# Nine load slots for row block 0, two second-round banks and re-timed side work in a two-round graph kernel

**Trace summary.** One profiled execution on the slowest core, in us unless ns is written; L12 is line 12 of the kernel. 1 busy time (PEld: TensorE's weight loads), 2 busy tenths in 40 slices (PEclk: granted clock), 3 DMA queues, 4 the chain that ended last, 5 costly groups with the idle time before them and its releaser, 6 DMA issues.

```text
span 990.4 us, 12446 instructions
## 1 busy us (share of the span) xinstructions
PE 924.8 (93%) x4354; PEld 430.4 (43%) x4354; DVE 734.2 (74%) x1257; ACT 630.3 (64%) x908; POOL 0.2 (0%) x4
## 2 busy tenths in 40 slices
PE   2678998999999999999999999999999899999997
PEld 0233444434444444444444444444444444444554
DVE  7878887999999997888877887868778234333454
ACT  6779999898887878788888887685746000000001
POOL 0000000000000000000000000000000000000000
PEclk9999999999999999999999999999999999999999
DMA  9999999999999998999999998988968200000001
GB/s 359 377 402 384 418 396 373 414 403 391 404 383 369 407 353 366 391 396 414 398 419 397 421 391 331 373 358 297 420 231 326 128 1 22 12 22 12 32 22 55
DMA packets 42545, 298.78 MB, mean 302 GB/s; under 512 B 4720, under 2 KB 4976, under 8 KB 7024
## 3 DMA queue, kind: packets, MB, share of 16 engines
q1 hardware_dynamic: 42480, 297.95, 75.3%
HBM read 293.73 MB, written 4.19 MB: 301 GB/s over the span
## 4 chain that ended last, share of the span: by engine, by line
PE 65%; DMA 13%; DVE 10%; ACT 6%; issue 5%; DVEq 0%; SPq 0%; ACTq 0%
PE bank_first L924 23%; PE bank_unit L961 20%; PE bank_both L931 15%; DMA adj_ring<-adj_dram 13%; ACT signs L463 3%; DVE f_ring L623 2%; DVE f_ring L628 2%; PE bank_unit L951 2%; PE bank_again L931 2%; PE bank_z L896 1%; DVE unpacked L583 1%; PE bank_again L951 1%; PE bank_first L951 1%; DVE acc L730 1%; DVE folded L645 1%
## 5 line engine op out<-in xcount | busy, mean ns | idle before, releaser
L924 PE MATMUL bank_first<-f_ring,h_parts 128*128 128x512 fp8e4 x1944 | 503.1, 382 | 53.9 <-DVE h_parts L611 27.8
L623 DVE SCALAR_TENSOR_TENSOR f_ring<-adj_ring,columns 128x2048 fp8e4<-128x2048 f32 x138 | 314.5, 2288 | 22.2 <-DMA adj_ring<-adj_dram 21.1
L924 PEld LDWEIGHTS bank_first<-f_ring,h_parts 128*128 128x128 f16 x1944 | 188.5, 98 | 291.6 <-DVE h_parts L611 31.5
L455 ACT ACTIVATE signs<-adj_ring 128x2048 uint8<-128x2048 uint32 x138 | 263.4, 1910 | 48.5 <-DMA adj_ring<-adj_dram 46.7
L463 ACT ACTIVATE signs<-adj_ring 128x1024 uint8<-128x1024 uint32 x236 | 264.2, 1124 | 27.4 <-DMA adj_ring<-adj_dram 23.9
L931 PE MATMUL bank_both<-f_ring,x_parts 128*128 128x512 fp8e4 x856 | 255.5, 380 | 0.0
L961 PE MATMUL bank_unit<-unpacked,x_parts 128*128 128x512 fp8e4 x1008 | 223.4, 379 | 2.6 <-DVE unpacked L678 2.6
L628 DVE TENSOR_SCALAR f_ring<-adj_ring 128x2048 fp8e4<-128x2048 f32 x125 | 152.2, 1222 | 43.7 <-DMA adj_ring<-adj_dram 40.6
L961 PEld LDWEIGHTS bank_unit<-unpacked,x_parts 128*128 128x128 f16 x1008 | 98.5, 98 | 118.1 <-issue 2.7
L678 DVE TENSOR_SCALAR unpacked<-packed 128x256 uint32<-128x256 uint32 (+1 forms) x348 | 63.4, 253 | 101.2 <-PE bank_unit L961 101.1
L931 PEld LDWEIGHTS bank_both<-f_ring,x_parts 128*128 128x128 f16 x856 | 83.9, 98 | 101.7 <-issue 1.1
(11 more groups left out here) (65 smaller groups left out, 311.2 us busy)
## 6 DMA issues: line engine op xcount, KB each, us to landing
adj_ring<-adj_dram SPq DMA_DIRECT2D x272, 1024.0 KB, 7.5
acc<-x_dram SPq DMA_DIRECT2D x4, 1024.0 KB, 9.9
adj_ring<-x_dram SPq DMA_DIRECT2D x1, 4096.0 KB, 13.4
out_dram<-adj_ring SPq DMA_DIRECT2D x16, 256.0 KB, 2.0
w_sb<-w_dram SPq DMA_DIRECT2D x1, 64.0 KB, 18.4
b_sb<-b_dram SPq DMA_DIRECT2D x1, 64.0 KB, 20.3
```

Of the source, the lines that this page charges most:

```text
L455: nc.scalar.activation(signs[:, SCALAR_TOOK[i] % 2, :], words, ACT.Sign, accum_out=filled_direct[:, k:k + 1]).then_inc(scalar_took, 1)
L623: nc.vector.scalar_tensor_tensor(out=to, in0=word, scalar=1.0, in1=code.broadcast_to([P, CHUNK]), op0=ALU.is_equal, op1=ALU.mult, saturate ...
L924: last = nc.tensor.matmul(bank_first[v.row % 2][:, :], part[:, v.c * TPC + t, :], adj_tile, start=i == FIRST_OF[v.row] and t == 0 and part ...
```

**Starting point.**

| what | value |
|---|---|
| three runs | 989.61, 993.75, 996.52 us; median 993.75 us |
| profiled execution | 992.3 us, its span 990.4 us |
| TensorE (PE) busy | 924.8 us (93%), 4354 matmuls recorded |
| VectorE (DVE) busy | 734.2 us (74%) |
| ScalarE (ACT) busy | 630.3 us (64%) |
| read from HBM, written | 293.73 MB, 4.19 MB |
| granted TensorE clock, mean | 0.995 of full speed |

**Task.**

```python
def _L0_gnn_ref(x, adj, W, b):          # x 8192x128, adj 8192x8192 of zeros and ones (about 16 ones a row)
    neigh1 = adj @ x
    x1 = swish(neigh1 @ W + b)
    neigh2 = adj @ x1
    x2 = swish(neigh2 @ W + b)
    return x2
h = maximum(layernorm(x), 0.0)
return x + _L0_gnn_ref(h, adj, W, b)    # all f32
```

**Change tried.**

- Five f32 ring slots instead of four, four fp8 slots instead of eight. While row block 0 is loaded there are four more f32 slots, laid over the buffer of x1, which is empty then: nine in all.
- Two banks for `bank_both` (by the parity of the row) instead of one, so that a row's second-round sums wait for those of two rows earlier instead of one. The bank for this is one of the two "again" banks, of which only one was used for sums.
- The low part of piece 0 of h is made after the first take, and the others at other places of phase 0.
- Row 0: column group 1 (chunks 2 and 3) is no longer packed, but loaded again in phase 11. The six "count" loads of phases 9 to 11 become four, at the end, after row 15.
- x1 of row 0: its sum is copied and multiplied by W ahead of the first visit of phase 1. The side visits begin after three own visits of row 1 instead of six.
- 18 early units with 23 chunks of work instead of 19 with 19; some have moved from phases 4 to 6 to phases 8 to 10. Two units are unpacked for the tail ahead of the bias of row 15, and the sum of the "again" bank is taken behind it. The last two rows of the tail change places.

```diff
-SLOTS = 4
-F8_SLOTS = 8
+SLOTS = 5
+F8_SLOTS = 4
+G_SLOTS = 4
+MORE_SLOTS = 4
...
-FIRST_GROUPS = {0: (2, 3, 4, 5, 6)}
-AGAIN_AT = {9: [(0, 0, "count")], 10: [(0, 1, "count"), (0, 2, "count")],
-            11: [(0, 3, "count"), (0, 14, "count"), (0, 15, "count")],
+SIDES_FROM = 3
+FIRST_GROUPS = {0: (1, 2, 3, 4, 5, 6)}
+AGAIN_AT = {11: [(0, 2, "again"), (0, 3, "again")],
             12: [(0, 4, "again"), (0, 5, "again"), (0, 6, "again")],
...
-MADE_BY_SCALAR = (9, 10, 11)
-
-EARLY_UNITS = [(2, 5, 0, 0), (2, 11, 0, 1), (2, 14, 1, 1),
-               (3, 11, 0, 2), (3, 14, 1, 2), (4, 3, 2, 2),
-               (4, 11, 0, 3), (4, 14, 1, 3), (5, 3, 2, 3), (5, 6, 3, 3),
-               (5, 11, 1, 4), (5, 14, 2, 4), (6, 3, 3, 4), (6, 6, 4, 4),
-               (6, 11, 1, 5), (6, 14, 2, 5), (7, 3, 3, 5), (7, 6, 4, 5), (7, 9, 5, 5)]
+END_COUNTS = [(0, c, "count") for c in (0, 1, 14, 15)]
+MADE_BY_SCALAR = (9, 11, 13)
+
+EARLY_UNITS = [(2, 10, 0, (0, 1)), (2, 14, 1, (1,)), (3, 11, 1, (2,)), (3, 14, 2, (2,)),
+               (4, 11, 1, (3,)), (4, 14, 2, (3,)), (5, 3, 3, (3,)), (5, 11, 1, (4,)), (5, 14, 2, (4,)),
+               (6, 3, 3, (4,)), (6, 11, 1, (5,)), (6, 14, 2, (5,)), (7, 3, 3, (5,)), (7, 7, 4, (4, 5)),
+               (8, 3, 5, (5,)), (8, 11, 2, (6, 7)), (9, 5, 3, (6, 7)), (10, 5, 4, (6, 7))]
 UNPACK_LEAD = 2
-
-VECTOR_LOW_BEFORE = {12: (3, 4, 5, 6), 15: (7,)}
-
-TAIL_ROWS = (2, 3, 4, 5, 6, 7, 1, 8, 14, 9, 0, 10, 11, 12, 13, 15)
+FIRST_OF_ROW_0 = [u[2] for u in EARLY_UNITS].index(0)
+
+SCALES_AFTER = {1: 1, 3: 2, 5: 3}
+VARIANCES_AFTER = {1: 2, 3: 3}
+LOW_AFTER = {0: (0,), 3: (1, 2), 4: (3,), 6: (4,), 8: (5,), 10: (6,), 13: (7,)}
+
+TAIL_ROWS = (2, 3, 4, 5, 6, 7, 1, 8, 14, 9, 0, 10, 11, 12, 15, 13)
...
-    return {"neigh": 0, "z": 1, "bias": 3, "swish": 3, "low": 5} if phase == 1 else \
-        {"neigh": 1, "z": 2, "bias": 5, "swish": 5, "low": 8}
+    if phase in (1, RB):
+        return {"neigh": -1, "z": -1, "bias": 0, "swish": 0, "low": 1}
+    return {"neigh": 1, "z": 2, "bias": 5, "swish": 5, "low": 8}
...
+LOAD_SLOT = [i % (SLOTS + MORE_SLOTS) if i < CH else i % SLOTS for i in range(len(VISITS))]
+SLOT_BEFORE = [max((j for j in range(i) if LOAD_SLOT[j] == LOAD_SLOT[i]), default=None) for i in range(len(VISITS))]
+LOADED = [16 * LOAD_SLOT[:i + 1].count(LOAD_SLOT[i]) for i in range(len(VISITS))]
...
-            bank_both = pb("bank_both")
+            bank_both = [pb(f"bank_both{i}") for i in range(2)]
...
+        more_ring = x1_parts[:, :, :, :].rearrange("p a t u -> p (a t u)").bitcast(f32)
+
+        def loaded(i):
+            s = LOAD_SLOT[i]
+            return ring[:, s, :] if s < SLOTS else more_ring[:, (s - SLOTS) * CHUNK:(s - SLOTS + 1) * CHUNK]
...
-                if v.kind == "both" and i == BOTH_OF[v.row][0] and v.row > 1:
-
-                    pe.wait_ge(both_taken, v.row - 1)
+                if v.kind == "both" and i == BOTH_OF[v.row][0] and v.row > 2:
+
+                    pe.wait_ge(both_taken, v.row - 2)
...
             tail_unpack(0)
+            tail_unpack(1)
             bias_x1(RB - 1)
-            tail_unpack(1)
             low_x1(RB - 1)
+            ve.wait_ge(visit_used, USED[AGAIN_OF[-1]])
+            ve.wait_ge(unit_added, EARLY)
+            nc.vector.scalar_tensor_tensor(out=acc[:, 0, :], in0=bank_again[:, :], scalar=UNSCALE, in1=acc[:, 0, :],
+                                           op0=ALU.mult, op1=ALU.add).then_inc(again_added, 1)
```

More of the change, by code:

```diff
@@ L97, in phase_visits @@
         return [(0, c, kind_of(0, c)) for c in range(CH)]
+    if row == RB:
+        return END_COUNTS
     runs = [[c for c in (2 * g, 2 * g + 1) if c >= row] for g in range(row // 2, GR)]
@@ L102, in phase_visits @@
         sides = [(n, 0, "side") for n in SIDE_ROWS]
-        mixed = order[:6]
-        for k in range(max(len(order) - 6, len(sides))):
-            mixed += sides[k:k + 1] + order[6 + k:7 + k]
+        mixed = order[:SIDES_FROM]
+        for k in range(max(len(order) - SIDES_FROM, len(sides))):
+            mixed += sides[k:k + 1] + order[SIDES_FROM + k:SIDES_FROM + 1 + k]
         return mixed + [(1, 0, "both")]
@@ L111, in phase_visits @@
     return [v for _, _, _, vs in sorted(placed) for v in vs]
-VISITS = [Visit(n, at, *v) for n in range(RB) for at, v in enumerate(phase_visits(n))]
+VISITS = [Visit(n, at, *v) for n in range(RB + 1) for at, v in enumerate(phase_visits(n))]
 INDEX = {(v.row, v.c, v.kind): i for i, v in enumerate(VISITS)}
@@ L136 @@
 BOTH_OF = {n: [i for i, v in enumerate(VISITS) if v.row == n and v.kind == "both"] for n in range(RB)}
-AGAIN_OF = {n: [i for i, v in enumerate(VISITS) if v.row == n and v.kind == "again"] for n in FIRST_GROUPS}
+AGAIN_OF = [i for i, v in enumerate(VISITS) if v.kind == "again"]
+LOAD_SLOT = [i % (SLOTS + MORE_SLOTS) if i < CH else i % SLOTS for i in range(len(VISITS))]
+SLOT_BEFORE = [max((j for j in range(i) if LOAD_SLOT[j] == LOAD_SLOT[i]), default=None) for i in range(len(VISITS))]
+LOADED = [16 * LOAD_SLOT[:i + 1].count(LOAD_SLOT[i]) for i in range(len(VISITS))]
 SIDES = [i for i, v in enumerate(VISITS) if v.kind == "side"]
-PHASE_END = {n: max(i for i, v in enumerate(VISITS) if v.phase == n) for n in range(RB)}
 def packed_groups(row):
@@ L171 @@
 EARLY = len(EARLY_UNITS)
-EARLY_PARTS = {(row, c) for _, _, row, c in EARLY_UNITS}
+EARLY_PARTS = {(row, c) for _, _, row, chunks in EARLY_UNITS for c in chunks}
 def tail_groups(row):
@@ L205, in graph_block @@
         ring = sb("adj_ring", [P, SLOTS, CHUNK], f32)
-        x_all = ring[:, :, :].rearrange("p s (t u) -> p (s t) u", u=U)
+        x_all = ring[:, 0:G_SLOTS, :].rearrange("p s (t u) -> p (s t) u", u=U)
         f8ring = sb("f8_ring", [P, F8_SLOTS, CHUNK], f8)
@@ L247, in graph_block @@
         bank_z = pb("bank_z")
-        bank_both = pb("bank_both")
+        bank_both = [pb(f"bank_both{i}") for i in range(2)]
         bank_unit = [pb(f"bank_unit{i}") for i in range(2)]
-        bank_again = [pb(f"bank_again{i}") for i in range(2)]
-        bank_flag = bank_again[1]
+        bank_again = pb("bank_again")
+        bank_flag = bank_again
         x_loaded = [sem(f"x_loaded{i}") for i in range(X_LOADS)]
         w_loaded = sem("w_loaded")
-        chunk_loaded = [sem(f"chunk_loaded{i}") for i in range(SLOTS)]
+        chunk_loaded = [sem(f"chunk_loaded{i}") for i in range(SLOTS + MORE_SLOTS)]
         vector_took = sem("vector_took")
@@ L300, in graph_block @@
         g_h_ready = sem("g_h_ready")
-        g_chunk_loaded = [sem(f"g_chunk_loaded{i}") for i in range(SLOTS)]
+        g_chunk_loaded = [sem(f"g_chunk_loaded{i}") for i in range(G_SLOTS)]
         g_chunk_used = sem("g_chunk_used")
@@ L344, in _ @@
                     sp.dma_start(b_sb[:, :], b.partition_broadcast(P)).then_inc(w_loaded, 16)
[L345 to L350, removed]
+                before = SLOT_BEFORE[i]
+                if before is not None:
+                    sp.wait_ge(vector_took, VECTOR_TOOK[before])
+                    if SCALAR_TOOK[before]:
+                        sp.wait_ge(scalar_took, SCALAR_TOOK[before])
+                sp.dma_start(loaded(i), adj[v.row, v.c]).then_inc(chunk_loaded[LOAD_SLOT[i]], 16)
             sp.wait_ge(vector_took, VECTOR_TOOK[-1])
@@ L371, in _ @@
                             sp.wait_ge(g_chunk_used, rb * CH + (rnd * RB * CH + c + 1))
-                            sp.dma_start(ring[:, c % SLOTS, :], adj[rb, c])\
-                              .then_inc(g_chunk_loaded[c % SLOTS], 16)
+                            sp.dma_start(ring[:, c % G_SLOTS, :], adj[rb, c])\
+                              .then_inc(g_chunk_loaded[c % G_SLOTS], 16)
                     if rnd == 0:
-                        sp.wait_ge(g_chunk_used, RB * CH + SLOTS)
+                        sp.wait_ge(g_chunk_used, RB * CH + G_SLOTS)
                         sp.dma_start(g_h, x_v).then_inc(g_x_reloaded, 16)
@@ L415, in copy_both @@
                 sc.wait_ge(visit_used, USED[BOTH_OF[row][-1]])
-                nc.scalar.activation(acc[:, row, :], bank_both[:, :], ACT.Copy, scale=UNSCALE)\
+                nc.scalar.activation(acc[:, row, :], bank_both[row % 2][:, :], ACT.Copy, scale=UNSCALE)\
                   .then_inc(both_taken, 1)
@@ L430, in side_copies @@
                 sc.wait_ge(side_first, n + 1)
-                nc.scalar.activation(parked(row), in_halves((bank_first[0] if n % 2 else bank_again[0])[:, :]),
+                nc.scalar.activation(parked(row), in_halves((bank_first[0] if n % 2 else bank_again)[:, :]),
                                      ACT.Copy, scale=UNSCALE).then_inc(side_parked, 1)
@@ L439, in make_f8 @@
                 sc.wait_ge(visit_used, USED[i] - F8_SLOTS)
-                sc.wait_ge(pack_steps, PACK_STEP[INDEX[0, 3, "pack"], 4] + 1)
-                sc.wait_ge(chunk_loaded[i % SLOTS], 16 * (i // SLOTS + 1))
-                nc.scalar.activation(f8ring[:, F8_SLOT[i], :], ring[:, i % SLOTS, :], ACT.Copy, scale=ONE8,
```

(93 more changed lines are left out.)

**Outcome.** Faster: a run takes 1.5% less time than it did.

The kernel after takes 978.86 us (median, 978.23 to 979.37) against 994.76 us in the same comparison: a ratio of 0.9847, interval 0.9823 to 0.9872, or 15.9 us less. The forecast was 983 us. The profiled execution took 978.23 us, with a span of 976.1 us against 990.4.

A forecast was written before the change was run, and what follows sets the result against it. TensorE was taken to set the time, with transfers deciding up to 300 us. The terms summed as 993.75 - 3 (start) + 2 (fewer units) - 8 (second bank) - 2 (tail), about 983 us, range 974 to 994.

The forecast's parts named there:

- TensorE's work is unchanged, only its idle time can go: Whole span: TensorE, busy 924.8 of 990.4 us, keeps the same matmuls, so only about 65 us of idle time can go.
- The second bank: From 400 us on: a second bank removes the second-round bank's 9.6 us of waiting in six waits; counted as 8 us gained.
- The start: Row block 0's loading: more slots, at most 4 us, and the first low part about 2.4 us earlier overlap; counted as 3 us.
- more slots in the first 100 us: First 100 us: more slots can raise 381 GB/s towards 398, worth at most 4 us.
- Fewer units in phases 4 to 6: Phases 4 to 6: TensorE has less to do while loads still decide; charged as 2 us lost.
- The tail: Start of the tail: the wait for the unpack, 2.6 us, should go; counted as 2 us gained.
- The way to the other side: Four fp8 slots: VectorE only four visits ahead stalls TensorE 1 us in each of fourteen phases; about 998 us without earlier gains.

**Why the prediction was right, and which of its terms were not.**

**Main cause.** The kernel became 15.9 us faster (994.76 to 978.86 us) for two reasons that add up to most of it. The second bank for the second-round sums took the wait for the merge off TensorE: put into the kernel before by itself it gave 8.4 us (993.84 to 985.39 us), and taken out of the kernel after it cost 10.2 us (989.06 us), with the wait for the merge back at 9.7 us in six pieces. The fifth ring slot kept the loads going while loads decide: with four ring slots and eight fp8 slots as before, the kernel after took 983.86 us, 5.0 us more, and with four and four 985.37 us. So the bank is worth 8.4 to 10.2 us and the slot 5.0 to 6.5 us, together 13.4 to 16.7 us. All the rest of the change nets to nothing that can be told apart: the kernel after with the old slot counts and the kernel before with two banks differ by exactly this rest, and took 983.86 and 985.39 us, at the same ratio of 0.9909 to the kernel before. Within this rest an earlier start and a worse tail work against each other, as told below.

**TensorE's work is unchanged, only its idle time can go: right.** The prediction said that the matmuls stay the same in number and only about 65 us of idle time were to be had. Busy time is 925.2 us against 924.8 us, and the idle time fell by 14.8 us in the trace.

**The second bank, forecast at 8 us: right, and the mechanism with it.** From 400 to 780 us TensorE was idle for 10.2 us before and is idle for 0.0 us after. The prediction added that the loads have room there once the six count loads leave phases 9 to 11. The traces agree: put into the kernel before, with these counts still in place, the second bank left 2.3 us of idle time in this stage, as waits for takes. The two times, 8.4 us gained by it alone and 10.2 us lost without it, are too close to show this by themselves.

**The start, forecast at 3 us: the term that failed.** The prediction held that transfers decide up to 300 us because the DMA share was 0.96 to 1.00, that more slots were therefore worth at most 4 us, and those in the first 100 us. But a share near 1.00 was not the highest rate. From 100 to 300 us the share was 1.00 at 398 GB/s before and 1.01 at 413 GB/s after, 79.63 MB against 82.63 MB, and the best slices of 5 us ran at up to 433 and 429 GB/s. What was short was the number of loads that may be under way: with four ring slots the rate kept falling to 380 GB/s or less (in eleven slices of 40 before, in five in each of the two runs of the kernel after with four ring slots), and with the fifth it did in two. An estimate of the loads under way, their number times the median time to landing over the 200 us, gives 2.8 before (76 of 7.4 us) and 3.5 after (79 of 8.9 us). The fifth slot paid most from 100 to 300 us, where the forecast credited nothing: TensorE did 191.9 us of work there, against 186.3 and 186.1 us in the two runs with four ring slots. What frees a slot late is mostly ScalarE's count: before, the queue that issues the loads waited 160.6 us of these 200 for counts and 10.6 us for takes, and around the deepest gap, 259 GB/s from 145 to 150 us, for counts alone, with ScalarE copying sums between them. That every gap comes in this way is an inference. The Trainium skill, page "DMA: Bandwidth & Descriptors", section "Where 436 GB/s comes from", gives 435 GB/s as the ceiling of the ports for one core; the 5 us slices of up to 433 GB/s here agree with it as a ceiling, and the mean of 398 GB/s lies below it. Slices of 2.5 us in the first 100 us read up to 436 GB/s in the kernel before and once 442 GB/s in it with the second bank alone.

**The four extra slots of row block 0 gave nothing.** The prediction had credited more slots in the first 100 us with up to 4 us. Without them the kernel took 978.98 us. Five slots already gave 404 GB/s in the first 100 us, as nine did; the longer queue only made single loads land later.

**The earlier work of the first 100 us.** TensorE was 5.9 us further on at 100 us. That did not come from slots, since 68.9 to 70.7 us of work were done there in the kernel after with every choice of slots, against 64.4 us before. By elimination it goes with the order: the first low part comes 2.8 us earlier (first wait to 17.0 us instead of 19.8), x1 of row 0 comes first, and the side visits, which have twice the matmuls for one load, come earlier. These were not run apart. While loads decide, much of such a lead is given back: with the old slot counts the idle time from 100 to 300 us was 13.7 us against 9.6 us before, so that of 6.3 us of lead 2.3 us were left at 300 us.

**Fewer units in phases 4 to 6, a charge of 2 us: about right with four ring slots, and taken back by the fifth.** The prediction charged 2 us because TensorE has less to do there while loads still decide. These phases lie between about 210 and 345 us, across two of the stages. From the bias of x1 of row 3 (in phase 4) to that of row 6 (in phase 7), TensorE was idle for 2.8 us before (232.2 to 355.8 us), for 4.9 and 4.7 us in the kernel after with four ring slots and eight or four fp8 slots, and for 2.3 us in the kernel after. The fewer units were not run apart from the rest.

**The tail, a gain of 2 us: the wrong sign.** The prediction saw that the wait for the unpack, 2.6 us, would go, and it shrank to 0.9 us. It did not see what the two parts of the same change would put in its place. More chunks of work in the early units left row 2 with two tail units instead of three, so the second unit of the tail already holds column chunk 15 and needs x1 of row 15, whose product, bias, swish and low part take until 783.1 us: a new wait of 2.9 us. And the counts, now last, end at 788.9 us on ScalarE; VectorE waits for them ahead of the third unit's unpack. Idle time after 780 us rose from 9.4 to 11.6 us: 1.0 us of it lies in these waits, and 1.2 us behind the last matmul, from which it took 6.7 us to the end of the span before and 7.8 us after. There is a loss in the busy time too: behind the wait of 2.9 us the granted clock was 0.58 of full speed from 784 to 788 us, mostly the lower of its two levels (1.2 of 2.4 GHz), and 32 matmuls took 8.77 us instead of 7.07 us. With another row first in the tail and three of the counts back in the middle both waits were gone, the granted clock stayed at 1.00 there, the tail's matmuls took 190.1 instead of 196.0 us from first to last, and the kernel took 973.05 us.

**The way to the other side, four fp8 slots: did not happen.** The prediction feared that with four fp8 slots VectorE runs too little ahead and stalls TensorE by 1 us a phase, for about 998 us. With four ring slots in both, eight fp8 slots gave 983.86 us and four 985.37 us, which the runs cannot tell apart; and with four fp8 slots TensorE had no wait at all from 400 to 780 us.

So the time lay within the range because the largest term was right, and by some luck: two other terms missed in opposite ways. Up to 400 us the prediction had a net gain of 1 us (3 less the charge of 2), and the idle time fell by 6.8 us; from 400 to 780 us it had 8 us against 10.2; in the tail it had a gain of 2 us against a loss of 2.2 us.

**What to carry to other kernels.**

A DMA busy share of 1.00 does not say that the loads run at their highest rate: compare the GB/s of the stage with that of its best slices, and if single slices are some 5% faster, try one more buffer before taking the loads for the limit; more than that one may only lengthen the queue, as nine slots did here. A wait that shows up in the same place once a phase, with TensorE as the limit, is worth nearly its full length when a second accumulator takes it away. When work is moved out of the tail, look at what the tail's first units then depend on: the shorter list may bring a result that is still being made into the second place.

**What the runs showed of the hardware.**

The DMA share read 1.00 at 398 to 405 GB/s and 1.01 at 413 GB/s. With five slots of 1 MB the first 100 us ran at 404 GB/s, and nine gave the same rate, with a median of 24.5 us to landing in the extra slots against 8.8 us.

The granted clock fell behind some short waits of TensorE and not behind others. In the kernel after it was 0.58 from 784 to 788 us, behind a wait of 2.9 us. With four ring slots and eight fp8 slots the same wait left 32 matmuls at 7.08 us, and the clock was 0.63 from 796 to 800 us, around a second wait of 2.6 us. In the kernel before, a wait of 2.6 us near the start of the tail left it at 1.00.
